# One core, a chain of four layers: set-up, layer norms and low parts in another order

## The chip, the cores and the metric

The kernel runs on one core of a Trainium2 chip. The metric is the device time in microseconds of one execution, as the median of several runs. A core has TensorE (PE in the profile, with its weight loads as PEld), VectorE (DVE), ScalarE (ACT), GpSimd (POOL) and SyncE (SP), which here only issues transfers (DMA). The engines run side by side and wait for each other on semaphores.

## The reference

```python
x = x + _L0_cond_ref(x, itok_B_2_61, W, bias)        # x @ W[category] + bias, one category for each batch row
x = x + _L1_cond_ref(x, itok_B_0_3, A, Bm, emb)      # low rank: (x A^T) B^T + embedding
x = x + _L2_cond_ref(x, itok_B_0_2, ...)             # gated FFN of one expert + shared FFN, mixed by a softmax gate
x = x + _L3_cond_ref(x, ...)                         # two EMA traces, gates, GELU, output matmul, layer norm
```

`x` is 2 x 2048 x 512 in float32. The low rank layer is linear, so the kernel multiplies it into the category's matrix ahead of the work: for each batch row one corrected matrix and one bias column (`turned`, `codes`, `corrections`, `matrix_parts`, `bias_column`). The FFN has 2048 inner columns for the expert and 2048 for the shared one.

## The kernel before

The work goes in four blocks of 1024 tokens, two for each batch row: `body(0, True)`, a loop over blocks 1 and 2 on every engine, and `body(3, False)`. A value that TensorE multiplies is split into a rounded high part (ScalarE, type fp32r) and a low part (the rest: VectorE or GpSimd), and each product is three matmuls of 128x512 (`three`, lines 558 to 560). The order on each engine is written out by hand; semaphores hold it together.

**Set-up.** For each batch row the category's weights are loaded (`v_raw`), turned on TensorE, made into codes (`codes`), corrected (`corrections` into PSUM; VectorE adds them, `matrix_parts`; ScalarE makes the high parts, `matrix_hi`) and stored in DRAM for the later blocks (`cat_stored`). The second row's is needed from block 2 on. In `body(0)`'s input stage `category` multiplies two halves of 512 tokens; `z_tiles` and `z_parts` take the results; `combos` on VectorE and `early_combos`, `mid_combos` and `late_combos` on ScalarE make sums T1 to T4 of their tiles and split them.

**Feed forward.** In each block 16 quads follow (`quad`, q from 0 to 15). A quad has two passes `up(0)` and `up(1)` (the two input matrices) of seven products each, a Winograd scheme on 2x2 tiles, and two `down` stages. On VectorE `sums(s, q)` makes of the seven products of a pass seven additions from PSUM; `up(s)` waits for the fifth addition of the pass before it, then for the sixth and seventh, for the split weights (`up_split`) and, within a pass, for its own first two additions. ScalarE copies the first product (`copy_first`), applies the GELU and makes the high parts of the weights (`up_hi`, `down_hi`) and of the products (`high`). GpSimd makes the weights' combinations (`combine`), their low parts (`up_rest`, `down_rest`) and those of the four products (`low`, line 479).

**Behind it.** EMA scans, gates and products follow in two halves of 512 tokens; `temporal(h)` and `out_rows(h)` are the last two on TensorE. `out_rows(h)` makes four rows of 128 tokens, and `layer_norm(h, i)` of each goes: statistics, scaled row (both VectorE), root (`inverse_std`, GpSimd), result (VectorE), store. The residual is turned by `z2_rows(h)` into PSUM banks 0 to 3; for the second half ScalarE copies it from there (`row_copy`, `z2_copied`). At the edge to the next block the next block's `category`, `combos` and first weights are woven in: VectorE does `combos(blk + 1, ...)` and behind it the four norms of the second half, then `sums(0, 0)` of the next block.

Of the kernel before, what the change touches and what calls it, by code (L numbers as in the profile page):

```python
# [29 lines left out]
F32 = mybir.dt.float32  # L30
# [35 lines left out]
def build(nc, t, out):  # L66
    ctx = ExitStack()
    with ctx:
# [146 lines left out]
        m_parts = ((w_hi[2], w_lo[2]), (w_hi[1], w_lo[1]))  # L215
        b_raw = (gate_acc[0:6 * RANK, :], units[0:6 * RANK, 0, :])
# [31 lines left out]
        def _(sp):  # L248
# [74 lines left out]
            for row in range(BATCH):  # L323
                sp.wait_ge(m_lo_ready, (row + 1) * KT)
                for pre, w in zip((pre_hi, pre_lo), m_parts[row]):
                    sp.dma_start(pre[PRE + row, :, :, :], w[:, :, :].bitcast(F32)).then_inc(cat_stored[row], ONE_DMA)
# [6 lines left out]
            def body(blk, nxt):  # L333
# [73 lines left out]
                for h in range(HV):  # L407
# [3 lines left out]
                    for i in range(TT):  # L411
                        sp.wait_ge(ids_loaded, IDS)
# [14 lines left out]
        def _(pool):  # L427
# [71 lines left out]
            def body(blk, nxt):  # L499

                def quad(q, side):
# [43 lines left out]
                for i in range(TT):  # L545
# [9 lines left out]
        def _(pe):  # L555
# [12 lines left out]
            def category(h, blk, bank_waits, tiles=range(KT)):  # L568
# [3 lines left out]
                for m in tiles:  # L572
# [3 lines left out]
                    for k in range(KT):  # L576
                        if h == 0 and m == 0 and first:
                            pe.wait_ge(m_lo_ready, k + 1)
                        mm = three(ps[:, Z_BANK + m, :], weight(2, k, m), (c_hi[:, k, :], c_lo[:, k, :]) if h and not first else zed(k, h),
# [28 lines left out]
            def corrections(row):  # L608

                pe.wait_ge(code_ready, row + 1)  # L610
                for i in range(KT):
                    if row and i == KT - 1:
                        pe.wait_ge(m_ready, row * KT + 1)
                    pe.matmul(ps[:, M_BANK[row][i], :], p_hi[0:6 * RANK, row, i * P:(i + 1) * P], b_w[row],
                              start=True, stop=True).then_inc(m_done, 1)
                pe.wait_ge(t_ready, row + 1)
# [7 lines left out]
            corrections(0)  # L624
            category(0, 0, lambda m: pe.wait_ge(m_ready, m + 1))
# [1113 lines left out]
```

## Time and profile before

| | |
|---|---|
| median of 3 runs | 2564.8 us (2564.41 to 2566.57) |
| profiled execution, its own time | 2563.82 us |
| its span, first to last instruction | 2562.0 us |
| mean granted TensorE clock | 0.998 |
| busy: PE, DVE, ACT, POOL | 2517.6, 1667.4, 978.1, 1552.6 us |

The span is one execution; what lies outside it (1.8 us) is the start and end of the program. Times in rows are us from the span's start. An engine that is busy 98% of the span leaves little to win, and only in the places where it waits.

### The profile page before, as it was taken

To read this page: it belongs to the slowest core of one execution; us is meant where nothing else is said; L and a number is where in the kernel's file an instruction comes from. 1 tells how busy PE (TensorE), PEld (TensorE's weight loads), DVE (VectorE), ACT (ScalarE), POOL (GpSimd) and SP (SyncE) were. 2 spreads that over 40 slices of the span, in tenths; PEclk is the share of its full clock that TensorE was granted. 3 is DMA by queue.
4 is the path that set the end of the run, shared out by engine and by line. 5 is a ranking of instruction groups with operands and counts; after the bars stand their busy time and mean duration, and the time that the engine had idled before them with its cause. 6 is when DMAs were issued, how large, how long until landed. Compare 5 with 4: busy or idle time off the path is not lost. (4 is left out here: it accounts for less than half of the span.)

```text
span 2562.0 us, 33888 instructions
## 1 busy us (share of the span) xinstructions
PE 2517.6 (98%) x11184; PEld 2076.4 (81%) x11184; DVE 1667.4 (65%) x2533; ACT 978.1 (38%) x1320; POOL 1552.6 (61%) x1481
## 2 busy tenths in 40 slices
PE   6999999999999999999999999999999999999998
PEld 4788888888878888888878888888887888888886
DVE  6656665667866555567776555666877666555577
ACT  4433333334533333324453333332444333333242
POOL 3988887710297777761049777775106877777400
PEclk9999999999999999999999999999999999999999
DMA  5232332223111111221412111213221211121220
GB/s 180 91 107 98 111 110 67 73 107 132 50 67 50 50 57 50 73 93 72 148 37 72 51 56 57 66 49 115 91 99 58 67 49 49 50 73 50 102 87 34
DMA packets 66652, 198.36 MB, mean 77 GB/s; under 512 B 8118, under 2 KB 8630, under 8 KB 60150
## 3 DMA queue, kind: packets, MB, share of 16 engines
q1 hardware_dynamic: 66550, 197.12, 22.1%
q8 instruction: 50, 0.82, 0.1%
q14 instruction: 52, 0.43, 0.1%
HBM read 174.03 MB, written 23.07 MB: 77 GB/s over the span
## 5 line engine op out<-in xcount | busy, mean ns | idle before, releaser
L479 POOL TENSOR_TENSOR p_lo<-units,p_hi 128x512 fp32r<-128x512 f32 x256 | 382.6, 1515 | 320.9 <-ACT p_hi L1004 320.9
L1384 DVE TENSOR_TENSOR act<-ps,act 128x512 f32<-128x512 f32 x576 | 390.0, 686 | 145.5 <-PE ps L560 129.1
L1004 ACT ACTIVATE p_hi<-units 128x512 fp32r<-128x512 f32 x256 | 160.4, 628 | 642.5 <-DVE units L1390 462.9
L558 PE MATMUL ps<-p_hi,w_lo_c 128*128 128x512 f32 x1024 | 399.6, 390 | 0.0
L559 PE MATMUL ps<-p_lo,w_hi_c 128*128 128x512 f32 x1024 | 398.4, 389 | 0.0
L560 PE MATMUL ps<-p_hi,w_hi_c 128*128 128x512 f32 x1024 | 398.4, 389 | 0.0
L465 POOL TENSOR_TENSOR w_lo_a<-raw_a,w_hi_a 128x512 fp32r<-128x512 f32 (+1 forms) x256 | 299.8, 1203 | 158.3 <-ACT w_hi_a L900 158.0
L1417 DVE TENSOR_TENSOR acc<-ps,acc 128x512 f32<-128x512 f32 x480 | 310.5, 686 | 41.2 <-PE ps L560 40.6
L558 PE MATMUL ps<-z_hi,w_lo_a 128*128 128x512 f32 x768 | 300.5, 391 | 10.3 <-DVE wide L1611 3.1
L465 POOL TENSOR_TENSOR w_lo_b<-raw_b,w_hi_b 128x512 fp32r<-128x512 f32 (+1 forms) x256 | 289.7, 1164 | 18.6 <-ACT w_hi_b L900 18.6
L560 PE MATMUL ps<-z_hi,w_hi_a 128*128 128x512 f32 x768 | 298.9, 389 | 0.0
L559 PE MATMUL ps<-z_lo,w_hi_a 128*128 128x512 f32 x768 | 298.9, 389 | 0.0
L491 POOL TENSOR_TENSOR rstd<-mean_var,neg_half 128x1 f32<-128x1 f32 x32 | 17.7, 552 | 449.2 <-DVE mean_var L1603 449.2
L558 PE MATMUL ps<-z_hi,w_lo_b 128*128 128x512 f32 x640 | 249.1, 389 | 0.0
L560 PE MATMUL ps<-z_hi,w_hi_b 128*128 128x512 f32 x640 | 249.0, 389 | 0.0
L559 PE MATMUL ps<-z_lo,w_hi_b 128*128 128x512 f32 x640 | 249.0, 389 | 0.0
L1390 DVE TENSOR_TENSOR units<-act,units 128x512 f32<-128x512 f32 x256 | 215.3, 841 | 24.4
L560 PEld LDWEIGHTS ps<-p_hi,w_hi_c 128*128 128x128 f32 x1024 | 192.2, 188 | 40.0
L558 PEld LDWEIGHTS ps<-p_hi,w_lo_c 128*128 128x128 f32 x1024 | 192.2, 188 | 39.7
L559 PEld LDWEIGHTS ps<-p_lo,w_hi_c 128*128 128x128 f32 x1024 | 192.2, 188 | 39.6
L1384 DVE TENSOR_TENSOR units<-ps,act 128x512 f32<-128x512 f32 x192 | 132.1, 691 | 141.6 <-PE ps L560 103.4
L558 PEld LDWEIGHTS ps<-z_hi,w_lo_a 128*128 128x128 f32 x768 | 144.1, 188 | 45.9 <-issue 4.4
(243 smaller groups left out, 4937.7 us busy)
## 6 DMA issues: line engine op xcount, KB each, us to landing
raw_a<-Wi_in SPq DMA_DIRECT2D x64, 512.0 KB, 3.3
raw_b<-Wi_in SPq DMA_DIRECT2D x64, 512.0 KB, 3.3
raw_c<-Wo_in SPq DMA_DIRECT2D x64, 512.0 KB, 3.6
wide<-g_in SPq DMA_DIRECT2D x8, 1024.0 KB, 5.7
w_hi_a<-pre_hi SPq DMA_DIRECT2D x8, 1024.0 KB, 4.9
w_lo_a<-pre_lo SPq DMA_DIRECT2D x8, 1024.0 KB, 7.0
w_hi_b<-pre_hi SPq DMA_DIRECT2D x8, 1024.0 KB, 4.8
w_lo_b<-pre_lo SPq DMA_DIRECT2D x8, 1024.0 KB, 7.0
```

The costliest lines, as they stand in the source:

```text
L465: ins = pool.tensor_tensor(flat(w_lo[s])[:, cols], raw[s][:, at, :].rearrange("p s n -> p (s n)"), flat(w_hi[s])[:, cols].bitcast(F32), AL ...
L479: pool.tensor_tensor(p_lo[:, i, :], units[:, i, :], p_hi[:, i, :].bitcast(F32), ALU.subtract).then_inc(p_lo_ready, 1)
L491: pool.tensor_tensor(rstd[:, i % 2, :], mean_var[:, i % 2, 1:2], neg_half[:, :], ALU.pow).then_inc(rstd_ready, 1)
L558: pe.matmul(dst, w[1], v[0], start=first, stop=False)
L559: pe.matmul(dst, w[0], v[1], start=False, stop=False)
L560: return pe.matmul(dst, w[0], v[0], start=False, stop=last)
L1004: act.activation(p_hi[:, tile_at, :], units[:, tile_at, :], ACT.Copy).then_inc(p_hi_ready, 1)
L1384: dve.tensor_tensor(dst, ps[:, bank, :], other, ALU.add).then_inc(sum_ready, 1)
L1390: dve.tensor_tensor(units[:, i, :], value, units[:, i, :], ALU.mult).then_inc(p_ready, 1)
L1417: dve.tensor_tensor(dst, ps[:, O_BANK + m, :], src, ALU.add).then_inc(acc_done, 1)
```

## The change

Five things are changed; none changes what is computed.

1. The second row's matrix: its codes come behind all four tiles of `category(1, 0)`; three corrections and the bias stand inside the first pass (`between`), the fourth behind it. VectorE adds and splits the matrix around the first `sums`; its high part lies in `wide`, its low part in `acc`, no longer in `w_hi[1]`, `w_lo[1]`. SP stores it in quad 1 and waits for the store there.
2. ScalarE makes tiles 2 and 3 of the second half one behind the other, and the copies of rows and `T4` follow.
3. At an edge between blocks VectorE does three norms ahead of the next `sums`. The fourth norm's scaled row stands in `sums(0, 0)` behind its second addition, its result behind the last. Its root on GpSimd comes behind `up_rest(1, blk, 0)`, and the load of the next `raw_b` ahead of the last row's store. The scaled rows lie in `act2[2]` and `act2[3]`.
4. In the first quad of each block VectorE makes the four products' low parts (`first_low`).
5. In the last block ScalarE copies the first half's rows too, `temporal(1)` waits for these copies, and the four norms of that half are spread among the gates.

```diff
...
-            for row in range(BATCH):
+            def store_matrix(row):
                 sp.wait_ge(m_lo_ready, (row + 1) * KT)
...
                         loads(q, *((mine, 0) if q < QF else (shared, QF)))
+                        if q == 1:
+                            store_matrix(1)
+                            sp.wait_ge(cat_stored[1], 2 * ONE_DMA)
...
-                    sp.wait_ge(up_split, passes + 2)
-                    up_weight(1, mine, 1)
...
                     for i in range(TT):
+                        if nxt and h and i == TT - 1:
+                            sp.wait_ge(up_split, passes + PASSES + 2)
+                            up_weight(1, bass.ds(expert1, 1), 1)
...
-                    low(blk, q, 1, 0)
-                    low(blk, q, 2, 2)
+                    if not first:
+                        low(blk, q, 1, 0)
+                        low(blk, q, 2, 2)
                     up_rest(1, blk, q + 1)
-                    low(blk, q, 3, 1)
-                    low(blk, q, 4, 3)
+                    if not first:
+                        low(blk, q, 3, 1)
+                        low(blk, q, 4, 3)
 
                 up_rest(1, blk, 0)
+                if not (isinstance(blk, int) and blk == 0):
+                    inverse_std(blk * (HV * TT) - 1, TT - 1)
                 quad(0, 0)
...
             turned(1)
-            category(1, 0, lambda m: pe.wait_ge(z_ready, m + 1), range(2))
+            category(1, 0, lambda m: pe.wait_ge(z_ready, m + 1))
             codes(1)
-            category(1, 0, lambda m: pe.wait_ge(z_ready, m + 1), range(2, 3))
-            corrections(1)
-            category(1, 0, lambda m: pe.wait_ge(z_ready, m + 1), range(3, KT))
-            pe.wait_ge(m_ready, BATCH * KT)
-            pe.wait_ge(c_ready, BATCH)
             pe.wait_ge(setup_dve, 5)
...
                 product(X0, s, A11, lambda k: zed(k, 0))
+                between()
...
-                up(0, blk, 0, first=True)
+                up(0, blk, 0, first=True, between=second_row)
+                if zero:
+                    corrections(1, range(3, KT))
                 up(1, blk, 0)
...
-                        if h:
+                        if h and nxt:
                             pe.wait_ge(result_ready, blk * (HV * TT) + (m + 1))
+                        elif h:
+                            pe.wait_ge(z2_copied, blk * TT + (m + 1))
...
-            def mid_combos(blk):
+            def late_combos(blk, copy=lambda i: None, code=lambda: None):
+                copy(0)
                 combo_part(T4, 0, blk)
                 z_part(2, blk)
-
-            def late_combos(blk, copy=lambda i: None):
-                copy(0)
-                for j, k in ((T2, 0), (T3, 0), (T3, 1)):
+                for j, k in ((T2, 0), (T3, 0)):
                     combo_part(j, k, blk)
                 copy(1)
-                for j, k in ((T2, 1), (T4, 1)):
+                code()
+                for j, k in ((T3, 1), (T2, 1), (T4, 1)):
                     combo_part(j, k, blk)
...
                         if s:
                             act.wait_ge(p_ready, (blk * NQ + q) * 4)
+                            if start:
+                                act.wait_ge(result_ready, blk * (HV * TT))
...
+                if not nxt:
+                    for i in range(TT):
+                        row_copy(i, 0)
                 for m in range(1, KT - 1):
                     temporal_part(1, m)
...
-                low((T2, 0), (T3, 0), (T3, 1), (T2, 1), (T4, 1))
+                low((T2, 0), (T3, 0))
+                code()
+                low((T3, 1), (T2, 1), (T4, 1))
                 z_low(3)
-                for i in range(TT):
+                for i in range(TT - 1):
                     norm(i)
...
                     add(u3, X[2], u2, 3, 1)
+                    if row:
+                        norm_scaled(blk * (HV * TT), 1, TT - 1)
...
                     add((units[:, 1, :], u2)[s], X[2], u2, 7, 4)
+                    if row:
+                        dve.wait_ge(z2_copied, blk * TT)
+                        norm_result(blk * (HV * TT), TT - 1, wide[:, CTX_IN + TT - 1, :])
...
+                def first_low():
+                    for order, i in ((1, 0), (2, 2), (3, 1), (4, 3)):
+                        dve.wait_ge(p_hi_ready, blk * (NQ * 4) + order)
+                        dve.tensor_tensor(p_lo[:, i, :], units[:, i, :], p_hi[:, i, :].bitcast(F32), ALU.subtract).then_inc(p_lo_ready, 1)
...
                 def feed_forward():
-                    sums(0, 0)
-                    sums(1, 0)
+                    if isinstance(blk, int) and blk == 0:
+                        for i in range(3):
+                            matrix_tile(1, i)
+                        bias_column(1)
+                        sums(0, 0)
+                        matrix_tile(1, 3)
+                        for i in range(KT):
+                            matrix_rest(1, i)
+                        sums(1, 0)
+                    else:
+                        sums(0, 0, row=True)
+                        sums(1, 0)
+                    first_low()
...
-                    for i in range(TT):
-                        layer_norm(0, i)
+                    layer_norm(0, 0)
+                    layer_norm(0, 1)
                 soma_gate(1, 0)
+                if not nxt:
+                    layer_norm(0, 2)
+                soma_gate(1, 1)
+                u_rest(1, 0)
+                if not nxt:
+                    layer_norm(0, 3)
...
```

## Rows read from the trace of the kernel before

**Rows 1.** Stretches: length, each engine's busy us, granted clock, DMA share, GB/s.

```profile
40.00:80.00 40.00, 29.62 (x131) 23.21 (x130) 27.12 (x40) 22.42 (x31) 17.38 (x18) 0.91 0.22 79
...
720.00:760.00 40.00, 40.00 (x178) 33.13 (x177) 23.34 (x36) 14.95 (x20) 39.16 (x37) 1.00 0.20 68
```

**Rows 2.** Waits of TensorE over the span: us in total, times, longest.

```profile
PE ps L558 <- DVE c_lo L1293: 8.1, 1, 8.1
PE ps L558 <- issue: 4.8, 3, 1.6
PE ps L558 <- DVE wide L1611: 3.1, 1, 3.1
PE ps L558 <- DVE act L1384: 2.3, 2, 1.7
...
PE ps L558 <- POOL w_lo_a L465: 1.4, 1, 1.4
```

**Rows 3.** Order of time on TensorE at the first edge between blocks.

```profile
680.86 0.47 PE L558 MATMUL ps<-w_hi_b,p_lo 128*128 128x512 f32 x1 [1.58 <-issue]
...
712.72 0.49 PE L558 MATMUL ps<-z_hi,w_lo_a 128*128 128x512 f32 x1 [1.65 <-DVE act L1384]
```

**Rows 4.** Order of time on GpSimd at the first edge.

```profile
692.49 0.55 POOL L491 TENSOR_TENSOR rstd<-mean_var,neg_half 128x1 f32<-128x1 f32 x1 [2.03 <-DVE mean_var L1603]
...
695.59 4.94 POOL L465 TENSOR_TENSOR w_lo_b<-raw_b,w_hi_b 128x512 fp32r<-128x512 f32 x4
...
704.31 0.74 POOL L453 TENSOR_TENSOR raw_b<-raw_b 128x256 f32<-128x256 f32 x1 [0.86 <-DMA raw_b<-Wi_in]
...
707.21 5.37 POOL L465 TENSOR_TENSOR w_lo_a<-raw_a,w_hi_a 128x512 fp32r<-128x512 f32 x4
```

**Rows 5.** Order of time on TensorE at the start: start, us, instruction, idle before.

```profile
42.97 0.39 PE L601 MATMUL ps<-w_hi_b,p_lo 128*128 128x512 f32 x1
...
48.01 0.86 PE L614 MATMUL ps<-p_lo,p_hi 96*128 96x512 f32 x3
...
49.62 1.05 PE L618 MATMUL ps<-t_col,units 16*128 16x1 f32 x8
...
65.30 0.79 PE L558 MATMUL ps<-c_hi,w_lo_a 128*128 128x512 f32 x1 [8.06 <-DVE c_lo L1293]
...
66.75 0.63 PE L558 MATMUL ps<-c_hi,w_lo_a 128*128 128x512 f32 x1
```

**Rows 6.** Order of time on VectorE at the start, low parts.

```profile
59.50 0.69 DVE L1293 TENSOR_TENSOR t_lo<-acc,t_hi 128x512 fp32r<-128x512 f32 x1 [0.69 <-ACT t_hi L871]
...
62.76 0.68 DVE L1293 TENSOR_TENSOR c_lo<-acc,c_hi 128x512 fp32r<-128x512 f32 x1
...
64.56 0.68 DVE L1293 TENSOR_TENSOR c_lo<-acc,c_hi 128x512 fp32r<-128x512 f32 x1
```

**Rows 7.** Transfers: KB each, us to landing.

```profile
pre_lo<-w_lo_b SPq DMA_DIRECT2D x1, 1024.0 KB, 7.0
```

**Rows 8.** Order of time on VectorE, first edge, and the loop's (last row).

```profile
673.57 2.90 DVE L1293 TENSOR_TENSOR z_lo<-units,z_hi 128x512 fp32r<-128x512 f32 x2
...
693.83 0.69 DVE L1598 BATCH_NORM_STATS2 stat<-ps 128x6 f32<-128x512 f32 x1
...
695.74 1.68 DVE L1611 SCALAR_TENSOR_TENSOR wide<-act,rstd,wide 128x512 f32<-128x512 f32 x1
697.35 0.68 DVE L1384 TENSOR_TENSOR act<-ps,units 128x512 f32<-128x512 f32 x1
...
700.24 0.68 DVE L1384 TENSOR_TENSOR units<-ps,units 128x512 f32<-128x512 f32 x1
...
1327.10 0.69 DVE L1384 TENSOR_TENSOR act<-ps,units 128x512 f32<-128x512 f32 x1 [1.61 <-issue]
```

**Rows 9.** Order of time in the last block, VectorE and TensorE.

```profile
2528.27 0.69 DVE L1598 BATCH_NORM_STATS2 stat<-ps 128x6 f32<-128x512 f32 x1
...
2545.05 0.47 PE L558 MATMUL ps<-w_hi_b,p_lo 128*128 128x512 f32 x1
```

More of the change, by code:

```diff
@@ L544, in body @@
                     up_rest(0, blk + 1, 0)
-                for i in range(TT):
+                for i in range(TT - 1 if nxt else TT):
                     inverse_std(blk * (HV * TT) + TT + i, i)
@@ L578, in category @@
                             pe.wait_ge(m_lo_ready, k + 1)
-                        mm = three(ps[:, Z_BANK + m, :], weight(2, k, m), (c_hi[:, k, :], c_lo[:, k, :]) if h and not first else zed(k, h),
+                        mm = three(ps[:, Z_BANK + m, :], weight(2, k, m), (c_hi[:, k, :], c_lo[:, k, :]) if h else zed(k, h),
                                    first=(k == 0), last=(k == KT - 1))
@@ L606, in codes, with corrections @@
                 mm.then_inc(t_done, 1)
-            def corrections(row):
+            def corrections(row, tiles=range(KT)):
                 pe.wait_ge(code_ready, row + 1)
-                for i in range(KT):
+                for i in tiles:
                     if row and i == KT - 1:
@@ L646, in product, with up @@
                 mm.then_inc(up_done, 1)
-            def up(s, blk, q, first=False):
+            def up(s, blk, q, first=False, between=lambda: None):
                 n = blk * PASSES + 2 * q + s
@@ L696, in emptied, with second_row @@
                     return lambda m: pe.wait_ge(acc_done, blk * EVACS + order * KT - KT + m + 1)
+                zero = isinstance(blk, int) and blk == 0
                 def results(m):
-                    if not (isinstance(blk, int) and blk == 0):
+                    if zero:
+                        pe.wait_ge(m_ready, BATCH * KT)
+                        pe.wait_ge(c_ready, BATCH)
+                    else:
                         pe.wait_ge(result_ready, blk * (HV * TT))
+                def second_row():
+                    if zero:
+                        corrections(1, range(3))
+                        bias_correction(1)
                 def quad(q, side, first=False):
@@ L850, in x_hi @@
                 act.wait_ge(x_loaded[h], blk * ONE_DMA + ONE_DMA)
-                act.activation(c_hi[:, :, :] if h and not (isinstance(blk, int) and blk == 0) else half(z_hi, h), xs(h), ACT.Copy).then_inc(x_hi_ready, 1)
+                act.activation(c_hi[:, :, :] if h else half(z_hi, h), xs(h), ACT.Copy).then_inc(x_hi_ready, 1)
             def z_tiles(h, blk, tiles=range(KT), u_waits=None):
@@ L915, in code_hi, with matrix_hi @@
                 act.activation(p_hi[0:6 * RANK, row, :], ps[0:6 * RANK, CODE_BANK[row], :], ACT.Copy).then_inc(code_hi_ready, 1)
-            def matrix_hi(row):
+            def matrix_hi(row, tiles=range(KT)):
                 dst = m_parts[row][0]
                 act.wait_ge(code_done, row + 1)
-                for i in range(KT):
+                for i in tiles:
                     act.wait_ge(m_ready, row * KT + i + 1)
@@ L984, in quad @@
                     down_hi(blk, q, side, down_free)
+                    if start and zero:
+                        matrix_hi(1, range(3))
                     act.wait_ge(sum_ready, n * SUMS + 3)
@@ L992, in quad @@
                     act.activation(units[:, 1, :], units[:, 1, :], ACT.Gelu_apprx_tanh).then_inc(gelu_ready, 1)
+                    if start and zero:
+                        matrix_hi(1, range(3, KT))
+                    if start:
+                        copy_first(1, q)
                     if not tail:
                         up_hi(0, blk, q + 1, pass_done(2 * q))
-                    copy_first(1, q)
+                    if not start:
+                        copy_first(1, q)
                     if zero and not start and isinstance(q, int) and q <= 2 * PRE:
@@ L1026, in w1_free @@
                     if zero:
-                        act.wait_ge(cat_stored[1], 2 * ONE_DMA)
+                        act.wait_ge(code_done, BATCH)
                     else:
@@ L1264, in x_lo, with combos @@
                 dve.wait_ge(x_hi_ready, blk * HV + h + 1)
-                hi, lo = (c_hi[:, :, :], c_lo[:, :, :]) if h and not (isinstance(blk, int) and blk == 0) else (half(z_hi, h), half(z_lo, h))
+                hi, lo = (c_hi[:, :, :], c_lo[:, :, :]) if h else (half(z_hi, h), half(z_lo, h))
                 dve.tensor_tensor(lo, xs(h), hi.bitcast(F32), ALU.subtract).then_inc(x_lo_ready, 1)
-            def combos(blk, norm=lambda i: None):
+            def combos(blk, norm=lambda i: None, code=lambda: None):
                 def z(m, h):
@@ L1361, in _ @@
             z_rest(0)
-            code_lo(1)
-            matrix_parts(1)
-            bias_column(1)
-            combos(0)
+            combos(0, code=lambda: code_lo(1))
             def body(blk, nxt):
@@ L1458, in quad @@
                     sums(1, q)
+                    if first and ffn == 0 and isinstance(blk, int) and blk == 0:
+                        dve.wait_ge(cat_stored[1], 2 * ONE_DMA)
                     for m in range(2):
```

103 lines of the change are left out of this document (54 added, 49 removed).

## The prediction

> **What bounds the kernel now.** I read the profile from the outside in: the stretches first, then the waits of TensorE, then the order of time around each wait. In the stretches the reader should see that between block edges TensorE has no idle time: 178 matmuls fill 40 us [rows 1], 0.225 us each, and the change neither adds nor removes a matmul. So only TensorE's waits can be won, and the list of them is short [rows 2]. Of the five waits shown, 8.1 us stand at the start, 4.8 us in three pieces of 1.6 and 2.3 + 1.4 us at the three edges between blocks, 3.1 us in the last block. I then read the order of time at each place.
>
> Two of the listed names need care. The wait called "issue" is that of the output rows: the first matmul of `out_rows(1)` needs `z2_copied`, which ScalarE gives only after work that itself waits for VectorE [rows 3]. And the wait of 1.65 us put down to VectorE [rows 3] is for two semaphores, the fifth sum and `up_split`. The fifth sum of the second pass is long done; GpSimd's last `w_lo_a` piece ends at 707.21 + 5.37 = 712.58 [rows 4], 0.14 us ahead of the matmul. GpSimd's chain ended that wait.
>
> **The start.** Today the second row's weights are finished ahead of the first quad: TensorE waits, VectorE makes the corrected matrix, then `combos`, and the second product starts at 65.30 [rows 5]. The change moves this behind. TensorE now does the two remaining category tiles at once (2 x 12 x 0.225 = 5.4 us), so the codes begin at 42.97 + 5.4 = 48.4 [rows 5] and the fourth tile is with ScalarE by about 49.3. `T4`'s high part follows, so VectorE's low part of it starts at about 49.9, where it was 59.50 [rows 6]. From there today's spacing holds: 62.76 - 59.50 = 3.3 us to the next group of low parts, two of these (1.2 us), then `code_lo` (0.85 us, two instructions of which the large one takes 0.68 us there too): `code_ready` at 49.9 + 5.3 = 55.2. The eighth low part, 64.56 + 0.68 - 59.50 = 5.7 us after the start, comes with `code_lo` ahead of it at 56.5. TensorE has meanwhile done its first product and waits; from 55.2 it does three corrections (0.86 us) and the bias column (1.05 us) [rows 5], and the second product starts at 57.2. That is 8.1 us earlier. Behind it stands the fourth correction, 0.45 us, which used to lie ahead. VectorE's three `matrix_tile` (0.68 us each), the bias and four `matrix_rest` stand around the first `sums`; they end at about 60.3 and 69.8, each ahead of the matmul that needs the freed bank, so I cost them at nothing; without that cover they cost 2.4 us and 2.7 us.
>
> After today's 8.1 us wait the clock is down: the mean granted clock of this stretch is 0.91 [rows 1], and a matmul of 0.39 us takes 0.63 us [rows 5], for about six matmuls, 1.5 us. In the new order TensorE idles some 3 us and then does small matmuls. Whether that lowers the clock too, no row decides. I take half of the price as won, 0.75 us, and keep 1.5 and 0 as ends. GpSimd's `w_lo_a` for the next quad is ready at about 75.0 where TensorE comes at 75.5: I take off 0.3 us for that. Start: 8.1 - 0.45 + 0.75 - 0.3 = 8.1 us; ends 4.7 (the vector chain 3 us late, no gain in clock) and 9.9 us.
>
> The store of the second matrix moves into the first quad of SP's queue, behind the loads of quad 1, and SP then waits for it. Queued behind are the first part load and the three weight loads of quad 2; POOL's `combine` waits for these. The stores issue at about 79 and take 7.0 us at most [rows 7], so the weights of quad 2 go out at about 86.5 and are split by 101; TensorE needs them at 105. Cost nothing, with 4 us of cover.
>
> **The block edges.** First wait: ScalarE's `copy(0)` moves ahead of `T4`'s high part, so the first row is copied 0.6 us after the fourth tile, before TensorE has finished its turns. The 1.58 us and about 0.15 us of a slow first matmul [rows 3] go: 1.7 us, three times; the later copies come in time because rows are 2.7 us apart. `combos` ends 0.15 us later for it.
>
> What then is late next is VectorE. It no longer does four layer norms ahead of the first sum but three, 2.58 us apart (0.55 + 2.03, [rows 4]); the scaled part of the fourth (from 693.83 to 695.74, 1.9 us, [rows 8]) stands behind the second sum. The second pass of TensorE needs the fifth sum. So of 2.58 us only 0.7 us leaves the chain to the fifth sum, less 0.15: its end moves from 700.92 [rows 8] to about 700.2. TensorE, 1.75 us earlier, would start that pass at 699.6 and now waits 0.6 us there. Next GpSimd: its `w_lo_b` starts when the third norm's root is done, not the fourth's, at 692.49 + 0.55 + 0.15 = 693.2 where it was 695.59, 2.4 us earlier [rows 4]. Behind it come the fourth root and one `combine`; the second `combine` waits 0.86 us for `raw_b` today, which covers that root's 0.55 us. SP issues this load when `w_lo_b` is done, so it lands 2.4 us earlier too. `w_lo_a` is ready at 712.58 - 2.4 = 710.2. TensorE comes at 709.75 and waits 0.5. First edge: 2.4 us. The third edge has the same shape (1.4 us of wait for `w_lo_a` [rows 2]) and works out to 2.3 us. The second edge is the loop's: the first sum starts late there, behind 1.61 us in which VectorE waits for nothing that the profile shows [rows 8], and TensorE waits 0.7 us for that sum. With the scaled part behind the second sum the fifth ends only some 0.8 us earlier, and TensorE, 1.7 us earlier, waits for it 1.6 us. I count 1.0 us there.
>
> Four low parts of each block's first quad go from GpSimd to VectorE (`first_low`), behind the second pass's products and ahead of the next `sums`. GpSimd is rid of 4 x 1.5 us. On VectorE they take 0.6 us apart where nothing disturbs and 2.90 / 2 = 1.45 us where GpSimd's `w_lo_a` runs beside them [rows 8]. The sixth product of the next pass needs the first sum: with 2.4 us of low parts there are 2.8 us to spare, with 5.8 us it is 0.4 us late. I take off 0.5 us over the three edges.
>
> The Trainium skill speaks against this step (SBUF — State Buffer, section Who interferes with whom): a VectorE instruction with two inputs in SBUF takes the read port that GpSimd needs, and whoever started first holds the other for the whole instruction. The row of 1.45 us agrees in direction; by the rule alone every one of the four would wait for a GpSimd piece at each edge and in the first block, 4 x 0.4 us in place of the 0.5 us taken off, and the sum would be 13.6 us.
>
> Edges: 2.4 + 2.3 + 1.0 - 0.5 = 5.2 us; ends 2 and 8.6 us (all listed waits there gone).
>
> **The last block.** Its first half's rows are copied from PSUM by ScalarE, so `temporal(1)` no longer waits for the layer norms; the 3.1 us go there. But VectorE still has its four norms, four gates and four low parts ahead of the last `out_rows`: from 2528.27 [rows 9], 4 x 2.6 + 8 x 0.6 + 0.3 of waiting, to 2543.7. The output rows start then instead of at 2545.05 [rows 9], and everything behind (four rows, four norms, the store) is as today. 1.4 us; ends 0.5 and 3.1 us. The four ScalarE copies cost nothing: ScalarE waits there for VectorE's scans, and what it makes late by 2 us is not read before they end; without that cover they cost 2 us.
>
> **Sum.** 8.1 + 5.2 + 1.4 = 14.7 us. The profiled execution took 2563.82 us (span 2562.0): 2549.1. The median of the three runs is 1.0 us above it, so 2550.1; I say 2550.
>
> **Rivals.**
> 1. The edges give nothing: `first_low` and the scaled norm in the middle of the sums make VectorE the bound, and TensorE waits in the second pass what it saved before. For it: the second edge already shows TensorE waiting for a sum. Against: at the other two the listed wait is GpSimd's, and GpSimd is 2.4 us earlier. By the Trainium skill's port rule named above it would be so at all four first quads. 2564.8 - 9.5 = 2555.3.
> 2. The start gives half, since the second row's work between `sums` holds up the first quad or the clock stays down: 4 us instead of 8.1, so 2554.2.
> 3. Everything pays in full: 9.9 + 8.6 + 3.1 = 21.6 us, 2543.2. Against: each of the three chains has another engine close behind.
> 4. Slower: SP's new wait for `cat_stored` in quad 1. It must outlast its 4 us of cover by the whole 14.7 us of gain and 5 us more, so the stores would have to take 7 + 4 + 20 = 31 us against 7.0 us today. That would give 2570. Nothing in the trace speaks for it.
> 5. Nothing changes: the waits named are only moved, because GpSimd's splits end the waits wherever VectorE's no longer do; then only the last block's 1.4 us and one edge's 1.0 us are left: 2562.4. Against: its busy stretches at the start begin 8 us earlier as well.
>
> **Chances.** Forecast within 3 us 0.55; rival 1 0.15, rival 2 0.12, rival 3 0.11, rival 4 0.02, rival 5 0.05. A measurement of this kernel tells about 0.2%, 5.1 us, from no change. Faster by more than that 0.93, within it 0.05, slower 0.02. For 8 in 10 the range takes in rivals 1 and 2 and half of the way to rival 3: 2545.5 to 2557.
>
> **What would show it.** Right: the first wait of 8.1 us shrinks to some 3 us and is for `p_hi`; the second product starts near 57; no "issue" wait ahead of the output rows; waits of about 0.5 us for `w_lo_a` and one of 1.5 us for a sum at the loop's edge; the last output rows start 1.4 us ahead of today in their distance to the end of `temporal(0)`. Wrong: a new wait in the first two quads for `w_lo_a` or for `acc`, VectorE low parts of 1.4 us each with TensorE waiting for the first sum behind them, or matmuls of 0.63 us over more than 3 us at the start.

## The result and the profile after

The changed kernel takes **2560.7 us** (median of 20 runs, 2555.96 to 2563.28) against 2565.23 us for the kernel before (20 runs, 2563.55 to 2566.60): a ratio of 0.9981, 95% interval 0.9974 to 0.9988. It is 4.5 us faster where 14.7 was forecast, and its time lies outside the range. Its profiled execution took 2561.32 us, 2.5 us less than that of before, with a span of 2559.5 us.

First the waits of TensorE in the changed kernel, the list that answers to [rows 2]; the columns are the total in us, the times and the longest.

```profile
PE ps L568 <- DVE act L1445: 5.9, 4, 1.5
PE ps L624 <- DVE p_hi L1264: 4.3, 2, 3.2
PE ps L568 <- DVE units L1445: 2.3, 3, 1.3
PE ps L568 <- issue: 2.1, 1, 2.1
...
PE ps L568 <- ACT act L990: 1.1, 1, 1.1
```

The 8.1 us for `c_lo`, the 3.1 us of the last block, the 4.8 us of "issue" at the edges and the 1.4 us for `w_lo_a` are all gone. Two waits are new: 5.9 us for the first sum `act`, in four pieces of 1.5 us (in [rows 2] the name stands for two other waits), and 1.1 us for ScalarE. And 3.2 us for `p_hi` stand at the start.

The four pieces belong to the four first quads. This is the first edge between blocks in order of time, rows of VectorE, GpSimd and TensorE; the columns are start, duration, instruction, and in brackets the idle time before it. They answer to [rows 3, 4, 8].

```profile
690.64 4.95 POOL L471 TENSOR_TENSOR w_lo_b<-raw_b,w_hi_b 128x512 fp32r<-128x512 f32 x4
...
697.48 0.50 PE L568 MATMUL ps<-z_hi,w_lo_b 128*128 128x512 f32 x1 [0.53 <-DVE units L1445]
...
711.17 4.67 DVE L1481 TENSOR_TENSOR p_lo<-units,p_hi 128x512 fp32r<-128x512 f32 x4
...
711.87 5.79 POOL L471 TENSOR_TENSOR w_lo_b<-raw_b,w_hi_b 128x512 fp32r<-128x512 f32 x4 [1.17 <-ACT w_hi_b L923]
...
715.76 0.68 DVE L1445 TENSOR_TENSOR act<-ps,units 128x512 f32<-128x512 f32 x1
...
716.49 0.50 PE L568 MATMUL ps<-t_hi,w_lo_a 128*128 128x512 f32 x1 [1.47 <-DVE act L1445]
```

The reader is to see four low parts taking 4.67 us, with a split of GpSimd beside them from 711.87 on. The first sum starts only at 715.76, and TensorE waits for it 1.47 us.

The start in order of time on TensorE, which answers to [rows 5]:

```profile
54.70 1.65 PE L624 MATMUL ps<-p_lo,p_hi 96*128 96x512 f32 x3 [3.23 <-DVE p_hi L1264]
56.28 1.86 PE L631 MATMUL ps<-t_col,act 16*128 16x1 f32 x8
58.07 0.80 PE L568 MATMUL ps<-c_hi,w_lo_a 128*128 128x512 f32 x1
...
62.93 0.63 PE L570 MATMUL ps<-c_hi,w_hi_a 128*128 128x512 f32 x1
```

The stretches of the changed kernel, columns as in [rows 1]; the granted clock is the third number from the end:

```profile
40.00:80.00 40.00, 36.77 (x153) 29.49 (x152) 34.56 (x47) 21.98 (x31) 23.82 (x21) 0.87 0.09 27
50.00:60.00 10.00, 6.77 (x22) 5.03 (x22) 9.87 (x15) 6.74 (x10) 4.48 (x3) 0.67 0.01 2
60.00:70.00 10.00, 10.00 (x38) 8.11 (x37) 6.75 (x13) 4.96 (x8) 6.84 (x10) 0.81 0.17 55
```

The clock of the start did not come back: 0.87 where it was 0.91. The three corrections take 1.65 us, where [rows 5] have 0.86, the bias column 1.86 where they have 1.05, and matmuls of 0.63 us follow up to 62.93.

In the first block's second quad, SP's issues and those who wait for them:

```profile
82.73 0.65 SPq L326 DMA_DIRECT2D pre_lo<-acc  x1
90.94 0.40 SPq L265 DMA_DIRECT2D wide<-L3T_in  x1
91.55 0.34 SPq L295 DMA_DIRECT2D raw_a<-Wi_in  x1
...
97.26 0.74 POOL L459 TENSOR_TENSOR raw_a<-raw_a 128x256 f32<-128x256 f32 x1 [8.53 <-DMA raw_a<-Wi_in]
...
100.30 1.70 ACT L923 ACTIVATE w_hi_a<-raw_a 128x1792 fp32r<-128x1792 f32 x1 [8.23 <-POOL raw_a L464]
101.91 0.58 ACT L990 ACTIVATE act<-ps 128x512 f32<-128x512 f32 x1
...
102.53 0.50 PE L568 MATMUL ps<-z_hi,w_lo_b 128*128 128x512 f32 x1 [1.09 <-ACT act L990]
```

SP's queue stands still from 83.4 to 90.9 on the new wait for the store. GpSimd waits 8.53 us for the load behind it, ScalarE 8.23 us for GpSimd, and TensorE 1.09 us for a copy out of PSUM that is queued on ScalarE behind that.

The end of the last block on TensorE, to [rows 9]:

```profile
2541.37 0.47 PE L568 MATMUL ps<-w_hi_b,p_lo 128*128 128x512 f32 x1 [2.07 <-issue]
...
2541.99 0.63 PE L570 MATMUL ps<-w_hi_b,p_hi 128*128 128x512 f32 x1
```

The output rows are earlier, but a new idle stretch of 2.07 us stands ahead of them and matmuls at the lower of the two clock levels behind it.

To see where the gain went I took each matmul's start in the trace of before less the start of the same matmul after. This **lead of TensorE** is worked out from the two traces, whose matmuls are in the same order behind the start:

| place | predicted | lead gained | lead behind it |
|---|---|---|---|
| the start, to the fourth correction (69 us) | +8.1 | +5.8 | 5.8 |
| first block, first sum of quad 1 (87.56 us) | 0 | -1.5 | 4.5 |
| first block, ScalarE's copy (102.53 us) | 0 | -1.4 | 3.0 |
| first edge | +2.4, low parts less 0.2 | +2.1, low parts -1.7 | 3.2 |
| second edge (the loop's) | +1.0, low parts less 0.2 | +0.5, low parts -1.6 | 1.9 |
| third edge | +2.3, low parts less 0.2 | +2.2, low parts -1.6 | 2.4 |
| last block to the output rows | +1.4 | +1.3 | 3.7 |
| last output rows | 0 | -1.6 | 2.1 |

(The 0.5 us that the prediction took off for the low parts over three edges stands in thirds. Between the places the lead drifts by some tenths.) At the edges and in the last block the gain is there nearly as forecast, without the low parts; at the start 2.3 us of it are missing. The rest is lost in three places: the low parts of the four first quads (6.4 us), ScalarE's copy (1.4) and the last output rows (1.6). What is left, 2.1 us, is near the 2.5 us between the two profiled executions; the medians are 4.5 us apart.

### The profile page after: what moved, and what is told of

It reads as the page before. It is cut to its first block, busy times and chain, and to the rows that moved or that the text cites. A ratio compares the mean times of both kernels' runs of the same rounds, so it can differ in the third digit from the quotient of the medians.

```text
span 2559.5 us, 33902 instructions
## 1 busy us (share of the span) xinstructions
PE 2523.0 (99%) x11184; PEld 2078.8 (81%) x11184; DVE 1684.6 (66%) x2549; ACT 981.6 (38%) x1324; POOL 1536.5 (60%) x1465
## 4 chain that ended last, share of the span: by engine, by line
PE 90%; DVE 6%; issue 2%; ACT 1%; DMA 1%; POOL 0%; SPq 0%; DVEq 0%; ACTq 0%; POOLq 0%
PE ps L568 30%; PE ps L570 30%; PE ps L569 30%; DVE stat L1410 1%; DVE act L1445 1%; DVE act L1416 1%; DVE units L1644 0%; DVE wide L1422 0%; DMA pre_lo<-acc 0%; DVE p_lo L1481 0%; DVE z_lo L1298 0%; DMA wide<-W_in 0%; PE ps L602 0%; DVE z_lo L1325 0%; DMA raw_a<-Wi_in 0%
## 5 line engine op out<-in xcount | busy, mean ns | idle before, releaser
L485 POOL TENSOR_TENSOR p_lo<-units,p_hi 128x512 fp32r<-128x512 f32 x240 | 358.9, 1515 | 330.0 <-ACT p_hi L1032 330.0
L471 POOL TENSOR_TENSOR w_lo_b<-raw_b,w_hi_b 128x512 fp32r<-128x512 f32 (+1 forms) x256 | 295.3, 1183 | 13.1 <-ACT w_hi_b L923 13.1
L1451 DVE TENSOR_TENSOR units<-act,units 128x512 f32<-128x512 f32 x256 | 209.3, 818 | 24.4
```

The source lines that it names most:

```text
L471: ins = pool.tensor_tensor(flat(w_lo[s])[:, cols], raw[s][:, at, :].rearrange("p s n -> p (s n)"), flat(w_hi[s])[:, cols].bitcast(F32), AL ...
L485: pool.tensor_tensor(p_lo[:, i, :], units[:, i, :], p_hi[:, i, :].bitcast(F32), ALU.subtract).then_inc(p_lo_ready, 1)
L1451: dve.tensor_tensor(units[:, i, :], value, units[:, i, :], ALU.mult).then_inc(p_ready, 1)
```

## The experiments

The theories as they stood after the first reading of the trace: the low parts on VectorE cost most of what is missing (A and B; the rivals say that the order of the sums or the earlier TensorE does), the clock at the start the next part (C; rival D), and the store's wait the rest (E; rival F). Every kernel was timed beside the kernel before, which took 2564.9 to 2565.4 us each time. In e4, e6, e8, e9 and e10 TensorE makes additional matmuls whose results are overwritten or not read; nothing else of the computation is changed in any. In the diffs a line with "-" is the changed kernel's, unless something else is said.

| kernel | median us (runs from, to) | ratio to before, 95% |
|---|---|---|
| changed kernel | 2560.70 (2555.96, 2563.28) | 0.9981 (0.9974, 0.9988) |
| e1 low parts on GpSimd | 2553.46 (2550.37, 2556.50) | 0.9952 (0.9939, 0.9966) |
| e2 low parts split | 2555.78 (2553.31, 2557.68) | 0.9960 (0.9946, 0.9973) |
| e3 GpSimd waits | 2554.99 (2553.01, 2558.82) | 0.9963 (0.9949, 0.9976) |
| e4 start filled | 2557.97 (2557.14, 2559.02) | 0.9972 (0.9961, 0.9984) |
| e5 = e1 + loads ahead of the store's wait | 2552.43 (2550.31, 2552.93) | 0.9949 (0.9935, 0.9963) |
| e6 = e5 + start filled | 2550.73 (2549.49, 2551.77) | 0.9944 (0.9931, 0.9958) |
| e8 = e6 + end filled | 2549.09 (2548.75, 2550.02) | 0.9939 (0.9926, 0.9953) |
| e9 = e8 with e3 in place of e1 | 2549.47 (2547.73, 2550.47) | 0.9939 (0.9925, 0.9953) |
| e10 = e8, start filled more | **2548.77** (2547.81, 2549.58) | 0.9936 (0.9923, 0.9950) |
| e7 = kernel before + `first_low` alone | 2572.20 (2571.68, 2573.54) | 1.0029 (1.0018, 1.0040) |

**e1: one part undone, the low parts back on GpSimd.**

```
-                    if not first:
-                        low(blk, q, 1, 0)
-                        low(blk, q, 2, 2)
+                    low(blk, q, 1, 0)
+                    low(blk, q, 2, 2)
...
-                    first_low()
                     quad(0, 1, first=True)
```

> The changed kernel with the four low parts of each first quad back on GpSimd, all else as changed. Theory A (first_low on VectorE, 4.67 us for four, makes the first sum of the next pass late by 1.5 us and more, four times): the four waits of 1.5 us for an act sum vanish, and the kernel is 6 to 8 us faster than the changed one, about 2553.5. Theory B (TensorE would wait there in any case, since GpSimd with 6 us more to do becomes late with the split weights): the waits are put down to w_lo_b or w_lo_a instead and the time stays at 2559 to 2562.

7.2 us faster than the changed kernel, as theory A had it. None of the four waits of 1.5 us is left: the list of TensorE's waits has no row for the first sum `act` on VectorE. The lead over the kernel before grows by 2.3, 0.6 and 2.1 us over the three edges, 5.0 in all, where the prediction had 5.7 for them without the low parts. Not all of the 7.2 us need be the low parts': in the two profiled executions, which are 7.9 us apart, 1.6 us arise only at the last output rows, where e1's matmuls stayed at the higher level behind the same wait:

```profile
2535.13 0.47 PE L566 MATMUL ps<-w_hi_b,p_lo 128*128 128x512 f32 x1 [2.07 <-issue]
2535.43 0.39 PE L567 MATMUL ps<-w_lo_b,p_hi 128*128 128x512 f32 x1
```

**e2: VectorE makes one low part ahead of the next sums and three behind the second of those sums.**

```
...
-                    first_low()
-                    quad(0, 1, first=True)
+                    first_low(((1, 0),))
+                    quad(0, 1, first=True, mid=lambda: first_low(((2, 2), (3, 1), (4, 3))))
```

> The changed kernel with the low parts still on VectorE, but only the first ahead of the next sums; the other three stand behind its second addition. Theory A: what costs is that four stand ahead of the first addition, so it is as fast as with the low parts on GpSimd, 2553 to 2555. Theory B (VectorE's load in this stretch is what costs, wherever it stands): the wait moves to the later additions, 2559 to 2562.

Theory A again, though 0.8 us above its upper end. The order of time on VectorE at the first edge shows what the split does:

```profile
714.32 0.68 DVE L1482 TENSOR_TENSOR p_lo<-units,p_hi 128x512 fp32r<-128x512 f32 x1
716.60 0.69 DVE L1445 TENSOR_TENSOR act<-ps,units 128x512 f32<-128x512 f32 x1 [1.60 <-ACT units L990]
...
718.03 3.65 DVE L1482 TENSOR_TENSOR p_lo<-units,p_hi 128x512 fp32r<-128x512 f32 x3
```

The three behind the sums are as slow as before (3.65 / 3 = 1.22 us each), but TensorE does not wait for a first sum any more. At the edges the place alone is enough. In the first block the wait for ScalarE is longer here, 3.8 us against 1.6 in e1:

```profile
98.84 0.74 POOL L459 TENSOR_TENSOR raw_a<-raw_a 128x256 f32<-128x256 f32 x1 [10.36 <-DMA raw_a<-Wi_in]
...
104.09 0.50 PE L568 MATMUL ps<-z_hi,w_lo_b 128*128 128x512 f32 x1 [3.79 <-ACT act L990]
```

TensorE comes to this wait no earlier than in e1 (100.3 and 100.0 us). What differs is the load of `raw_a`: GpSimd gets it 6.7 us after SP issued it, in e1 4.5 us. Behind the longer wait seven matmuls of 0.63 us follow. Together this is most of the 4.2 us between the profiled executions of e2 and e1, and it lies in the first block, not at the edges. Why the load took longer is not shown.

**e3: the order of the change is kept, and GpSimd starts its split of the next weights only when the four low parts are done.**

```
+                    if first:
+                        pool.wait_ge(p_lo_ready, (blk * NQ + q) * 4 + 4)
                     up_rest(1, blk, q + 1)
```

> The changed kernel where GpSimd starts the next w_lo_b of the first quad only when VectorE has made the four low parts, so that the two do not run side by side. Theory A1 (the four take 4.67 us in place of 2.4 because GpSimd reads SBUF beside them): they take 2.5 to 3 us, the first sum is 2 us earlier, the four waits of 1.5 us vanish and the time is 2554 to 2556. Theory A2 (they are slow for the wait on ScalarE's high parts, which end at the same time): they stay at 4 us or more and the time at 2560 or above.

Theory A1. First the groups of VectorE's low parts in the changed kernel (in all four first quads: minimum, median and maximum in ns, first and last start):

```profile
L1481 DVE TENSOR_TENSOR p_lo<-units,p_hi x16: 677/1224/1775, 82.2 to 1970.3; 128x512 fp32r<-128x512 f32 x16
```

The same group in e3:

```profile
L1483 DVE TENSOR_TENSOR p_lo<-units,p_hi x16: 676/679/682, 82.6 to 1966.3; 128x512 fp32r<-128x512 f32 x16
```

And the first edge in order of time, in e3:

```profile
711.75 2.48 DVE L1483 TENSOR_TENSOR p_lo<-units,p_hi 128x512 fp32r<-128x512 f32 x4
...
714.39 4.52 POOL L471 TENSOR_TENSOR w_lo_b<-raw_b,w_hi_b 128x512 fp32r<-128x512 f32 x4 [3.12 <-DVE p_lo L1483]
```

All sixteen low parts take 0.68 us once GpSimd is still, four of them 2.48 us in place of 4.67, and GpSimd's split takes 4.52 us in place of 5.79. GpSimd waits 3.1 us for them, where it waited 1.2 us for ScalarE, and TensorE has no wait for GpSimd's weights. ScalarE's high parts, theory A2, are not what holds the four up. The Trainium skill (SBUF — State Buffer, section Who interferes with whom) says that a VectorE instruction with two SBUF inputs and a GpSimd instruction that reads SBUF exclude each other, by a lock that the first one holds to its end. The runs agree in this: each of the two is longer only where the other runs beside it, and the longest low part of the changed kernel, 1.78 us, is about 0.68 us and one of GpSimd's four pieces (4.52 / 4 = 1.13 us). The lock itself stands in no row.

**e4: the idle time at the start is filled.** TensorE makes the first product of the first block three times, the first two where it waited for the codes.

```
...
+                for _ in range(fill):
+                    for k in range(2):
+                        three(ps[:, X0, :], (operands(w_hi[s], A11, k), operands(w_lo[s], A11, k)), zed(k, 0), first=(k == 0), last=(k == 1))
                 product(X0, s, A11, lambda k: zed(k, 0))
                 between()
...
```

> The changed kernel in which TensorE makes its first product three times in block 0 instead of waiting 3.2 us for code_ready; only the last counts. Theory C (the clock falls because TensorE waits there, and costs 12 matmuls 0.2 us each and the small ones 0.8 us twice): no matmul of 0.63 us behind the first product, the second product starts at about 56.9, and the time is 3.5 to 4.5 us less, about 2557, with less spread. Theory D (the clock falls whatever TensorE does in those 3 us, because of the small matmuls behind): the rows stay at 0.63 us and the time at 2560 to 2561.

Theory C in part: 2.7 us faster where C said 3.5 to 4.5 and D 0 to 0.7, and seven runs within 1.9 us where the changed kernel's twenty lie within 7.3. Its order of time at the start:

```profile
54.53 0.96 PE L624 MATMUL ps<-p_lo,p_hi 96*128 96x512 f32 x3 [0.51 <-DVE p_hi L1267]
55.43 1.05 PE L631 MATMUL ps<-t_col,act 16*128 16x1 f32 x8
56.41 0.59 PE L568 MATMUL ps<-c_hi,w_lo_a 128*128 128x512 f32 x1
...
57.65 0.63 PE L568 MATMUL ps<-c_hi,w_lo_a 128*128 128x512 f32 x1
```

The second product starts at 56.4 where 56.9 was expected and where the prediction had 57.2. But seven matmuls of 0.63 us are still there, where C expected none.

**e5: e1, and SP issues the up-projection weights of quad 2 ahead of its wait for the store** (e1 has the lines with "-").

```
...
-                        loads(q, *((mine, 0) if q < QF else (shared, QF)))
+                        loads(q, *((mine, 0) if q < QF else (shared, QF)), up=(q != 2))
                         if q == 1:
                             store_matrix(1)
+                            ups(2, mine, 0)
                             sp.wait_ge(cat_stored[1], 2 * ONE_DMA)
```

> The changed kernel with the four low parts back on GpSimd and, beside that, the quad-2 up-projection weights issued on SP's queue ahead of its wait for the store of the second matrix. Without the second edit the kernel takes 2553.5 us and TensorE waits 1.6 us for ScalarE near 101 us. Theory E (the store wait holds back the load of raw_a, GpSimd's combine waits for it, ScalarE's high part behind that, and the copy out of PSUM that TensorE needs is queued behind ScalarE's high part): raw_a is loaded some 8 us earlier, the 1.6 us wait goes, 2551.9. Theory F (raw_a was not the last: GpSimd's pieces or the other loads end that wait anyway): a wait of over 1 us stands at the same place under another name, 2553 or more.

Theory E by the trace; the time, 2552.4, lies between E and F. In e5 the rows of SP, GpSimd and ScalarE are:

```profile
84.54 1.92 SPq L295 DMA_DIRECT2D raw_a<-Wi_in  x1
...
93.27 0.74 POOL L464 TENSOR_TENSOR raw_a<-raw_a 128x256 f32<-128x256 f32 x1 [0.64 <-DMA raw_a<-Wi_in]
...
96.33 1.71 ACT L926 ACTIVATE w_hi_a<-raw_a 128x1792 fp32r<-128x1792 f32 x1
97.94 0.58 ACT L993 ACTIVATE act<-ps 128x512 f32<-128x512 f32 x1
```

The load is issued 7 us earlier than in the changed kernel and the wait for ScalarE (1.6 us in e1) is gone from the list. The medians differ by 1.0 us, which the two intervals don't separate.

**e6: e5 with the start filled as in e4.**

> The kernel of the run before this one, and TensorE makes the first product of the first block three times in place of waiting for the codes. Theory C (what the clock lost at the start in the changed kernel comes from TensorE standing idle there): the three corrections take 0.9 to 1.0 us and not 1.65, some 2 us more are gained, 2549.5 to 2550, with less spread between runs. Theory D (VectorE and GpSimd are as late as TensorE in the first quad, so what TensorE is earlier it waits again): 2551 to 2552, with new waits of 1 to 2 us between 60 and 110 us.

1.7 us faster than e5, between C and D by time. By the trace it is C: no new wait over 0.2 us between 60 and 110 us, corrections of 0.96 us, and behind the start TensorE is 2.3 us ahead of e5. In this execution 1.6 us of that go again at the last output rows, which run at the lower level here and did not in e5's. Matmuls of 0.63 us are left at the start, as in e4.

**e8: e6 with nine matmuls into a free bank ahead of the last output rows.**

```
+                            if i == 0 and not nxt:
+                                pe.wait_ge(result_ready, blk * (HV * TT) + 1)
+                                for k in range(3):
+                                    three(ps[:, ROW_BANK[0][0], :], weight(0, k, 0), zed(k, 1), first=(k == 0), last=(k == 2))
                             pe.wait_ge(z2_copied, blk * TT + (0 if nxt else TT) + i + 1)
```

> The kernel of the run before this one, and in the last block nine matmuls into a free bank between the last turns and the last output rows, where TensorE waits 2.1 us. Theory G (that wait lowers the clock in part of the executions, and the output rows behind it then take 1.6 us longer): the granted clock stays at full speed to the end, the median falls by 0 to 1 us and the slowest runs by 1.6 us. Theory H (the clock at the end has another cause, or the matmuls delay the output rows): the same as the run before or up to 1 us slower.

This fits theory G: the median falls by 1.6 us, more than expected, and the slowest run by 1.8, though the two intervals overlap. The stretch in e6 without the fill, then in e8:

```profile
2530.00:2540.00 10.00, 8.33 (x30) 6.73 (x31) 5.03 (x10) 2.58 (x5) 0.55 (x1) 0.83 0.07 27
```

```profile
2530.00:2540.00 10.00, 10.00 (x45) 7.99 (x44) 6.42 (x14) 1.84 (x4) 1.09 (x2) 1.00 0.08 31
```

The two stretches alone don't show that the fill did it, since the profiled executions of e1, e2, e3 and e5 have no fill and stay at 1.00 behind this wait too. The runs say more: the three slowest of e6 have a mean granted clock of 0.997 (2550.7 to 2551.8 us) and the other two 0.998 (2549.5 and 2550.4), while all five of e8 have 0.998.

**e10: e8 with the first product made four times.** The edit is `fill=3` for `fill=2`.

> The same fastest kernel with the first product of the first block made four times and not three. Theory C (idle time alone lowers the clock at the start): the last 0.5 us of waiting for the codes goes, matmuls of 0.63 us behind the corrections go, up to 1.5 us faster: 2547.6 to 2549. Theory D (the corrections and the bias column, small matmuls, lower the clock whatever stands ahead of them): the same rows of 0.63 us, 2549 to 2550.2, since the fourth copy costs 1.36 us and hides only 0.5.

Theory C, and not D: with no idle time left ahead of the corrections the lower level is gone from the start.

```profile
56.61 0.86 PE L627 MATMUL ps<-p_lo,p_hi 96*128 96x512 f32 x3
57.40 1.05 PE L634 MATMUL ps<-t_col,act 16*128 16x1 f32 x8
...
58.71 0.40 PE L572 MATMUL ps<-c_lo,w_hi_a 128*128 128x512 f32 x1
```

The stretches of e10 at the start:

```profile
50.00:60.00 10.00, 10.00 (x54) 7.94 (x53) 9.33 (x13) 8.12 (x12) 3.23 (x2) 1.00 0.12 49
60.00:70.00 10.00, 10.00 (x45) 7.98 (x44) 9.87 (x17) 6.99 (x11) 8.15 (x11) 1.00 0.17 54
```

In time the step is 0.3 us, within the spread of both, since the additional matmuls cost nearly what the clock gives back. This is the fastest kernel of the study, 16.6 us below the kernel before and 11.9 below the changed one.

**e9: e8 with the low parts on VectorE and GpSimd waiting for them, as in e3.**

> The fastest kernel so far (low parts on GpSimd, quad-2 weights ahead of the store's wait, both fills; 2549.1 us) with the low parts of the first quad back on VectorE as the change has them, and GpSimd's split of the next weights waiting for them. Theory A (in the change the four instructions are slow only because GpSimd works in SBUF beside them): they take 0.6 to 0.7 us each, no wait for the first sum at the edges, 2549 to 2550.5. Rival (moving them to VectorE costs by itself, since they stand ahead of the next sums): 2553 to 2556.

Theory A: 2549.5 against 2549.1 us, and low parts of 676 to 680 ns. Where GpSimd is kept still, moving them to VectorE costs nothing; nor does it gain.

**e7: the kernel before with `first_low` alone.** Its diff against the kernel before is the four lines of `first_low`, the call behind `sums(1, 0)`, and `if not first:` ahead of GpSimd's four `low`.

> The kernel before with one part of the change alone: VectorE makes the four low parts of each block's first quad, between the second pass's sums and the next quad's, and GpSimd no longer does. Theory B (these four instructions stand ahead of the first sum that TensorE needs, and beside GpSimd's splits they take 1.2 us each, so the part costs by itself some 2 us at each of the three edges and 1.5 us in the first block): 2571 to 2573. Theory I (they cost only because TensorE comes earlier in the changed kernel; in the kernel before there is the room of 2.8 us that the prediction counted): 2565 to 2567.

Theory B: 7.2 us slower than the kernel before, as much as e1 wins back from the changed kernel. The profiled executions are 9.1 us apart: 6.1 us arise ahead of the last block, and 2.8 us in it, where twelve matmuls of 0.63 us follow the wait of 3.1 us for `wide`; in the kernel before none follows it. Its first edge:

```profile
717.59 4.68 DVE L1417 TENSOR_TENSOR p_lo<-units,p_hi 128x512 fp32r<-128x512 f32 x4
722.19 0.68 DVE L1386 TENSOR_TENSOR act<-ps,units 128x512 f32<-128x512 f32 x1
...
722.92 0.50 PE L560 MATMUL ps<-t_hi,w_lo_a 128*128 128x512 f32 x1 [1.47 <-DVE act L1386]
```

The same 1.47 us as in the changed kernel. So the cost is there without the other four parts of the change, and not because TensorE comes earlier.

## Why the prediction was wrong

**The low parts: the term that failed, -0.5 us where it measured -6.4.** By the lead they cost 1.5 us in the first block and 1.7, 1.6 and 1.6 at the edges; by the runs, e1 and e7, 7.2, part of which may be the clock at the end. Two things were off. The duration was seen: 1.45 us beside GpSimd stood in the text, and 1.22 came. The room was not. The prediction said that 2.4 us of low parts would leave 2.8 us to spare and that 5.8 us would be only 0.4 late, which is a room of over 5 us ahead of the first sum. The trace of before has the answer in two rows that I did not use, one of VectorE and one of TensorE:

```profile
718.29 0.69 DVE L1384 TENSOR_TENSOR act<-ps,units 128x512 f32<-128x512 f32 x1 [2.20 <-ACT units L969]
...
719.70 0.40 PE L558 MATMUL ps<-t_hi,w_lo_a 128*128 128x512 f32 x1
```

VectorE idles 2.20 us ahead of that sum, and the sum's end, 718.98, lies 0.72 us ahead of its matmul: the room is 2.9 us. That is about what the prediction had as left over behind 2.4 us of low parts. With 2.48 us (e3) all fits, with 4.67 us it is 1.8 us late, and 1.47 us of that were TensorE's wait. I had also costed the first block's first quad at nothing, where the same four stand (1.45 us of wait at 87.56). The sentence on the Trainium skill's port rule pointed the right way; the price beside it, 0.4 us for each of four quads, came from the same wrong room.

**The start: 8.1 forecast, 5.8 measured; its chain right, its clock wrong.** The codes were ready at 54.7 (forecast 55.2) and the eighth low part ended at 56.0 (56.5). But TensorE did the corrections and the bias column at half its clock, 3.5 us in place of 1.9, and the second product started at 58.1 and not 57.2; eleven matmuls of it then ran at 0.63 us, where the kernel before has five behind its wait. In the terms of the sum: 7.2 us instead of 8.1 to the second product, -1.2 instead of +0.75 for the clock behind it, -0.25 instead of -0.45 for the fourth correction, and nothing instead of -0.3 for `w_lo_a`. e4's fill wins 2.7 us by the medians and e6's 1.7; by the lead behind the start it is 2.5 and 2.3. The bound of "no gain in clock" was too mild an end: the clock could get worse, and did. Rival 2 had named a clock that stays down; it put the start at 4 us. The upper end, 9.9 us, does not follow from its terms either: 8.1 - 0.45 + 1.5 is 9.2, without the 0.3.

**The store's wait: costed at nothing, 1.1 us of wait.** The forecast that the weights go out at about 86.5 and that 4 us cover them failed: SP issued at 91.6, since the stores went out at 82.2 to 83.4 and not at 79, and SP then waited 7.6 us. I followed the splits, which TensorE needs at 105, and left out that ScalarE takes its instructions in order: a copy out of PSUM, needed 101 to 102, is queued behind the high part of those very weights. In e2 and e3 this wait is 3.8 and 3.1 us. With the loads ahead of the store's wait (e5) it is gone. Rival 4 named the place, though not this path.

**The edges without the low parts: nearly right, 4.8 for 5.7 (5.0 in e1).** The first "issue" waits went; the waits for the fifth sum are 0.53 us at the first edge (forecast 0.6) and 1.33 at the loop's (1.6). GpSimd's `w_lo_a` is in time, where 0.5 us of wait was forecast.

**The last block: right, +1.3 for 1.4**, and its output rows wait 2.07 us, which the prediction did not look at. Behind that the clock fell in the profiled execution, and 1.6 us went. In those of e1, e2, e3 and e5 it did not fall behind the same wait; in that of e8, with the gap filled, neither.

Rival 1 had the right engine: VectorE became the bound by `first_low`. It put its place in the second pass, where the waits were as forecast; it is the first pass of the next quad. Its time, 2555.3, needed the other three losses as well to come to 2560.7. Rival 5's time, 2562.4, is nearest by number, but not its reason: no wait is put down to GpSimd's splits.

## What to carry to other kernels

When work is put ahead of an instruction that another engine waits for, take the room from the trace as the idle time ahead of that instruction plus the distance from its end to the waiting one, and set the loaded duration against it, in every place where the pattern repeats. Work that is moved from GpSimd to VectorE runs beside what GpSimd does next, and here two-input work on both was slow on both. A wait on the engine with slack was worth as much as the move undone (e9 against e8, 2549.5 and 2549.1 us), and another place (e2) took the waits at the edges away too. A wait on a queue is followed through every engine that takes its instructions in order, to the last copy queued behind it, and a removed wait is worth its length only if TensorE's clock stays up over what is left of it.

## What the runs showed of the hardware

An idle time of 0.5 us ahead of 2 us of small matmuls was followed by the lower clock level: in e4 the corrections and the bias column ran at 0.96 and 1.05 us and then seven matmuls took 0.63 us, and the profiled executions of e6, e8 and e9 show the same. With that half microsecond filled (e10) the same small matmuls ran at 0.86 and 1.05 us and the granted clock was 1.00 from 50 to 70 us. The mean granted clock was 0.999 in all five runs of e10 and 0.998 in all five of e8. So the small matmuls alone did not lower it. The idle time decided, as far as these two kernels show; e10 also has six more full-size matmuls ahead, which no run separates from it.

The length of an idle time alone does not decide. Ahead of the last output rows TensorE waits 2.06 to 2.08 us in seven of these kernels. In the profiled executions of the changed kernel, e4 and e6 matmuls of 0.63 us follow, in those of e1, e2, e3 and e5 none. Likewise the wait of 3.1 us in the last block is followed by twelve in e7 and by none in the kernel before. What makes the difference is not shown.

The spread of the times goes with the clock. Of the changed kernel's twenty runs the eight with a mean granted clock of 0.996 took 2560.7 to 2563.3 us, the five with 0.998 or 0.999 took 2556.0 to 2559.6. The runs of e10, which has no gap at the codes and none ahead of the last rows, have one mean clock and spread over 1.8 us. That the fills steady the time fits this, but five runs stand against twenty there, and the five of e5, without any fill, spread over only 2.6 us.

What stays open: the medians of e1, e5, e6 and e8 fall in steps of 1.0 to 1.7 us whose intervals overlap, so the single steps rest on the traces.
